# A graph layer on one core: finished rows normalised, turned and their means taken in the edge pass, turned columns stored for the feed-forward, and the mixing branch run ahead of the finishing

## The chip, the cores and the metric

One Trainium2 chip, one core. The metric is the device time of one execution in microseconds (us), the median of three runs.

## What is computed

There are 6250 nodes with 256 features and 106250 edges, sorted by destination. In the kernel's own words:

```python
xn = layernorm(x)
x1 = x + gnn(xn[src] @ W[:256] + edge_attr @ W[256:], summed per destination, times deg**-0.5)
x1 = x1 + mix(xn)                  # linear attention over 8 heads, then gelu(.. @ w1) @ w2
xf = layernorm(x1)
route = top2(softmax(mean over nodes(xf) @ Wr ..))   # one choice of two experts for all nodes
x2 = x1 + layernorm(xf + w0 * ffn[e0](xf) + w1 * ffn[e1](xf)) * gamma + beta
```

The expert choice needs the mean of `xf` over every node, so no feed-forward can begin before the last node's row is finished.

## The kernel before

The program has three parts, with the order of each engine written out by hand and semaphores between engines.

**Table.** `x` is normalised and written to the table `xn_table` in HBM (to about 107 us).

**Edge pass** (107 to 1191 us). The 106250 edges go through in 70 groups; group `t` has three steps, q = 3t, 3t+1, 3t+2, and every engine walks the same loop over q. For each step SP loads 512 edge rows (`edge_load`, L373) and POOL issues four gathers of 128 rows of `xn_table` (L540) into one of RS = 6 slots of `ring`; `strip_sums` (L826, L836) on PE turns one slot into partial sums. POOL may only gather into a slot that PE has read, so it can be at most six steps, two groups, ahead. Per group follow the copy `fl` (ACT, `evict`), its `transposes`, the copy `fl_t`, and `project` (L854, 850), and DVE adds four column strips to `acc` (`sums`, L1189).

Beside this, in steps 0 to 108, keys and values are built for 50 tiles. Then 25 chunks of 250 nodes are handled, each in two parts:

- *Mixing* of chunk c begins at step MIX[c]. At that step `turn_mix` (L906) transposes the chunk's table rows in PSUM bank `ps_xt`; ACT and DVE split them (`turned`, L635, `turned_lo`); `mix_first` (L917) one step later, `gelus` (L662) two, `mix_second` (L930) three, `mixed` (L1239) four; `store_base` (L673) on ACT's queue writes the 250 KB to `base_rows` in HBM at five. SP loads the chunk's table rows `xnr` and its rows of `x`, `xch`, in `mix_load` (L389), written in SP's loop at step MIX[c]+3; it waits there on `s_mn`, the mean of chunk c-4.
- *Finishing* of chunk c begins with group FIN[c]: `node_columns` (L946) on PE transposes its sums from `acc` into bank `ps_f`; `degree_rows`; a group later `node_rows` (L1273) on DVE adds base and sums into `xnr`, which ACT stores to `x2_rows` (`store_rows`, L689, 250 KB), and takes the statistics; `row_roots`, `row_scales`. Two groups later `mean` (L960) on PE multiplies the rows by their scales into a bank column (eight matmuls of one column) and DVE adds it to `mean_c` (`add_mean`).

The two number lists come from these lines:

```python
FIN.append(max(DONE[c] + 1, FIN[-1] + 1 if c else -(-(FOLD + 8) // TS)))
MIX = [TS * g - 3 for g in FIN]
```

FIN is 38, 39, ... 56 for chunks 0 to 18 (one chunk in every group), then 58, 60, 63, 66, 69, 71. MIX is therefore one group ahead of it for every chunk, up to 210. The last edge group is 69.

`node_columns` of chunk c waits until `node_rows` of chunk c-1 has read the bank (`s_x2`), and `mix_first` of the chunk two further follows it on PE in the same step.

**Feed-forward** (1195 to 1521 us). PE forms the logits (L1088), DVE and ACT the softmaxes, SP reads `top_i` and loads the chosen weights. SP fetches the rows back (`fetch`, L457, in two pieces each, two chunks in flight), four chunks before the weights and 21 behind them, and then stores results (`store`). ACT normalises the rows (`rows`, L742) into `xl`; PE transposes them (`turn`, L1048, four transposes) into `ps_xt`; ACT and DVE split them (`rows_hi`, `rows_lo`). PE's order is `first(c+1)` (L1056, 48 matmuls), `turn(c+2)`, `second(c)` (L1069, 48 matmuls).

Before each part's end stands `general` (L326), a branch that every engine takes or skips on the value of `ok_i`; here it is skipped.

Of the kernel before, what the change touches and what calls it, by code (L numbers as in the profile page):

```python
# [14 lines left out]
P = 128  # L15
# [37 lines left out]
XS = 4  # L53
# [8 lines left out]
MIX = [TS * g - 3 for g in FIN]  # L62
STEPS = FIN[-1] + 3
assert MIX[0] >= FOLD + 5
# [9 lines left out]
def gps_layer(nc, x, src_l, dst_l, edges, wgnn, hbias, wkv_l, wq_t, bkv_l, bq_l, kln_g, kln_b, vln_g, vln_b,  # L74
              w1, b1_l, w2, b2, wr, br, fw1, fb1_l, fw2, fb2, gamma, beta, out):
    ctx = ExitStack()
    with ctx:
# [8 lines left out]
        x2_d = nc.dram_tensor("x2_rows", [N, D], F32, kind="Internal").ap()  # L86

# [10 lines left out]
        mean_c = sb("mean_c", [P, KC])  # L98
        rt = sb("rt", [1, 16, EX])
# [35 lines left out]
        xch = sbe("xch", [TN, XS, 2, D])  # L135
        xnr = sbe("xnr", [TN, XS, 2, D])
# [75 lines left out]
        bnx = sbx("bnx", [TN, 2, 2])  # L212

# [3 lines left out]
        DEG, MEAN = 3 * P, 3 * P + 4  # L217
# [11 lines left out]
        def wide(ap, n, m):  # L229
# [17 lines left out]
        s_xk, s_bd = ([sem(f"s_{n}{u}") for u in range(XS)] for n in ("xk", "bd"))  # L247
# [10 lines left out]
        s_dc, s_yt, s_dr, s_sqd, s_nrm, s_x2, s_fs, s_fv, s_sdn, s_nrm2, s_r2, s_mn, s_mr, s_gl = (sem(f"s_{n}") for n in (  # L258
            "dc", "yt", "dr", "sqd", "nrm", "x2", "fs", "fv", "sdn", "nrm2", "r2", "mn", "mr", "gl"))
        s_xd = [sem(f"s_xd{u}") for u in range(XS)]  # L260
# [7 lines left out]
        s_xl2, s_xtp, s_xlb, s_xb, s_g2, s_od, s_rn, s_res, s_out = ([sem(f"s_{n}{u}") for u in range(2)] for n in (  # L268
            "xl2", "xtp", "xlb", "xb", "g2", "od", "rn", "res", "out"))
# [41 lines left out]
        def xslot(n):  # L311

            return n % XS

        def kv_rows(n):

            return 16 * (n // XS + 1)

        def mix_rows(c):

            return 16 * len(range(xslot(c), NT, XS)) + 32 * (c // XS + 1)
# [36 lines left out]
        def _(sp):  # L358
# [26 lines left out]
            def kv_load(n):  # L385
                wait_past(sp, s_xt, n - XS + 1)
                sp.dma_start(xnr[:, xslot(n), 0, :], table[n * TN:(n + 1) * TN, :]).then_inc(s_xk[xslot(n)], 16)

            def mix_load(c):  # L389
                pair = lambda a: a[c * CN:(c + 1) * CN, :].rearrange("(t p) d -> p t d", p=TN)  # L390
                if c < XS:
                    sp.wait_ge(s_xt, NT)
                else:
                    sp.wait_ge(s_bd[xslot(c)], 16 * (c // XS))
                    sp.wait_ge(s_xd[xslot(c)], 16 * (c // XS))
                    sp.wait_ge(s_mn, c - XS + 1)
                sp.dma_start(xnr[:, xslot(c), :, :], pair(table)).then_inc(s_xk[xslot(c)], 16)
# [18 lines left out]
            for q in range(TS * STEPS):  # L416
# [7 lines left out]
                if mix_at(q, 3) is not None:  # L424
                    mix_load(mix_at(q, 3))
# [1131 lines left out]
```

## Time and profile before

| | |
|---|---|
| median of three runs | 1524.67 us (1523.78 to 1525.86) |
| span of the profiled execution | 1520.6 us; this execution's own run time is not listed, the three runs lie 3.2 to 5.3 us above the span |
| busy in the span | PE 1146.8, POOL 945.1, DVE 707.1, ACT 503.0 us |
| chain that ended last | POOL 36%, PE 34%, issue 12%, DMA 12%, ACT 3% |
| transfers | 282.22 MB, mean 186 GB/s |

The page's busy shares average over three parts that differ. A row of a timeline reads: start in us, duration in us, engine, line, operation, what it writes <- what it reads, count, and in brackets the idle time before it and who ended it. A queue engine (SPq, ACTq) is the issue of a transfer, not the transfer.

### The profile page before, as it was taken

To read this page: it belongs to the slowest core of one execution; us is meant where nothing else is said; L and a number is where in the kernel's file an instruction comes from. 1 tells how busy PE (TensorE), PEld (TensorE's weight loads), DVE (VectorE), ACT (ScalarE), POOL (GpSimd) and SP (SyncE) were. 2 spreads that over 40 slices of the span, in tenths; PEclk is the share of its full clock that TensorE was granted. 3 is DMA by queue.
4 is the path that set the end of the run, shared out by engine and by line. 5 is a ranking of instruction groups with operands and counts; after the bars stand their busy time and mean duration, and the time that the engine had idled before them with its cause. 6 is when DMAs were issued, how large, how long until landed. Compare 5 with 4: busy or idle time off the path is not lost.

```text
span 1520.6 us, 23263 instructions
## 1 busy us (share of the span) xinstructions
PE 1146.8 (75%) x7706; PEld 873.0 (57%) x7706; DVE 707.1 (46%) x1736; ACT 503.0 (33%) x976; POOL 945.1 (62%) x1005
## 2 busy tenths in 40 slices
PE   0167767786777676767787988887578499999997
PEld 0034444454444443446665776665356499999997
DVE  7144554545454554244443444423222356666665
ACT  5511111111111111133333333222212367667764
POOL 5577777777777777777776575767772033334333
PEclk9998988888888988789888787978877699999999
DMA  9976766776667764988777677878762340000001
GB/s 262 298 246 216 221 208 208 226 220 215 210 211 227 226 208 143 284 254 250 240 243 241 207 243 220 251 235 278 239 201 75 119 136 21 23 24 20 20 24 31
DMA packets 201977, 282.22 MB, mean 186 GB/s; under 512 B 20085, under 2 KB 172891, under 8 KB 200632
## 3 DMA queue, kind: packets, MB, share of 16 engines
q1 hardware_dynamic: 149243, 159.25, 34.3%
q0 software_dynamic: 39888, 108.97, 23.3%
q10 hardware_dynamic: 12750, 12.80, 2.6%
q8 instruction: 50, 0.82, 0.2%
q14 instruction: 46, 0.37, 0.1%
HBM read 255.35 MB, written 25.60 MB: 185 GB/s over the span
## 4 chain that ended last, share of the span: by engine, by line
POOL 36%; PE 34%; issue 12%; DMA 12%; ACT 3%; DVE 2%; SPq 1%; POOLq 0%; ACTq 0%; DVEq 0%
POOL ring L540 35%; PE bank L1065 9%; PE bank L1076 9%; DMA xch<-x 8%; PE bank L850 3%; PE bank L836 3%; DMA ring<-xn_table,src_sb 3%; PE bank L966 2%; PE bank L968 2%; PE bank L927 1%; PE bank L937 1%; DMA acc<-x 1%; PE bank L914 1%; PE bank L957 1%; ACT L687 1%
## 5 line engine op out<-in xcount | busy, mean ns | idle before, releaser
L540 POOL DMA_INDIRECT ring<-xn_table,src_sb x831 | 813.7, 979 | 297.8 <-issue 246.5
L836 PE MATMUL bank<-ring,s 128*32 128x512 f32 x1662 | 260.1, 706 | 242.8 <-DMA ring<-xn_table,src_sb 233.1
L836 PEld LDWEIGHTS bank<-ring,s 128*32 128x32 f32 x1662 | 39.5, 115 | 313.4 <-issue 289.4
L850 PE MATMUL bank<-fl_t,wg 128*128 128x128 f32 x1120 | 205.9, 360 | 2.8 <-ACT fl_t L602 2.8
L850 PEld LDWEIGHTS bank<-fl_t,wg 128*128 128x128 f32 x1120 | 196.5, 272 | 3.2 <-ACT fl_t L602 3.2
L1195 DVE TENSOR_TENSOR acc<-acc,bank 128x96 f32 x277 | 70.6, 255 | 178.7 <-DVE acc L1195 104.6
L591 POOL TENSOR_TENSOR rx<-vex,half 125x2 f32<-125x2 f32 x25 | 17.7, 707 | 183.1 <-DVE nmx L1469 183.1
L1200 DVE TENSOR_TENSOR xt_lo<-bank,xt_hi 128x250 fp32r<-128x250 f32 (+1 forms) x75 | 37.9, 505 | 190.8 <-ACT xt_hi L602 190.8
L1065 PE MATMUL bank<-xf_hi,fw_hi 128*128 128x256 f32 x400 | 113.6, 284 | 9.0 <-DVE fw_lo L1495 6.0
L1448 DVE TENSOR_TENSOR h_lo<-h,h_hi 128x512 fp32r<-128x512 f32 x100 | 95.1, 956 | 51.3 <-ACT h_hi L602 50.9
L648 ACT ACTIVATE kvn<-xc 125x512 f32<-125x512 f32 x50 | 31.5, 630 | 261.8 <-DVE xc L1208 261.8
L1076 PE MATMUL bank<-fw_hi,h_hi 128*125 128x256 f32 x400 | 113.8, 284 | 0.0
L1065 PE MATMUL bank<-xf_lo,fw_hi 128*128 128x256 f32 x400 | 113.7, 284 | 0.0
L1065 PE MATMUL bank<-xf_hi,fw_lo 128*128 128x256 f32 x400 | 113.3, 283 | 0.0
L1076 PE MATMUL bank<-fw_hi,h_lo 128*125 128x256 f32 x400 | 111.7, 279 | 0.0
L1076 PE MATMUL bank<-fw_lo,h_hi 128*125 128x256 f32 x400 | 111.7, 279 | 0.0
L761 ACT ACTIVATE h<-bank,fb1c 128x256 f32<-128x256 f32 x200 | 83.5, 469 | 85.0 <-PE bank L1065 83.3
L602 ACT ACTIVATE xt_hi<-bank 128x250 fp32r<-128x250 f32 (+1 forms) x75 | 33.5, 447 | 205.3 <-PE bank L914 120.4
L844 PEld LDWEIGHTS bank<-ident,fl 128*128 128x128 f32 x280 | 32.9, 154 | 100.2 <-ACT fl L602 65.1
L1065 PEld LDWEIGHTS bank<-xf_hi,fw_hi 128*128 128x128 f32 x400 | 77.0, 193 | 9.4 <-DVE fw_lo L1495 6.1
L667 ACT ACTIVATE hm<-bank,bm 128x250 f32<-128x250 f32 x50 | 20.7, 466 | 176.7 <-PE bank L927 176.7
L1065 PEld LDWEIGHTS bank<-xf_lo,fw_hi 128*128 128x128 f32 x400 | 76.9, 192 | 0.0
(202 smaller groups left out, 2350.1 us busy)
## 6 DMA issues: line engine op xcount, KB each, us to landing
ring<-edges SPq DMA_DIRECT2D x207, 512.0 KB
ring<-xn_table,src_sb POOLq DMA_INDIRECT x831
xnr<-xn_table SPq DMA_DIRECT2D x50, 125.0 KB
xnr<-xn_table SPq DMA_DIRECT2D x25, 250.0 KB
xch<-x SPq DMA_DIRECT2D x25, 250.0 KB
base_rows<-xch ACTq DMA_DIRECT2D x25, 250.0 KB
x_rows<-xnr ACTq DMA_DIRECT2D x25, 250.0 KB
out<-res SPq DMA_DIRECT2D x25, 250.0 KB
```

The source lines that it names most:

```text
L540: pool.indirect_dma_start(out=to, out_offset=None, in_=table, in_offset=bass.IndirectOffsetOnAxis(ap=index, axis=0),).then_inc(done, 16)
L602: return nc.scalar.activation(o, i, ACT.Copy)
L648: nc.scalar.activation(kvn[:, n % 2, :], xc[:, :], ACT.Square).then_inc(s_sq, 1)
L761: nc.scalar.activation(h32[:, f, :], bank[q][:, (f % 2) * CW:(f % 2 + 1) * CW], ACT.Gelu, bias=fb1c[:, f:f + 1]).then_inc(s_gel, 1)
L836: mm = pe.matmul(ps_seg[t % 2][j * W:(j + 1) * W, :], lhsT=s32[:, t % 3, j * TS + i, :].bitcast(F32), rhs=ring[:, u, j, :], start=i == 0, ...
L844: mm = pe.transpose(ps_t[:, c * P:(c + 1) * P], fl[:, c * P:(c + 1) * P], ident[:, :])
L850: mm = pe.matmul(ps_y[:, o * P:(o + 1) * P], lhsT=wg[:, c, o * P:(o + 1) * P], rhs=fl_t[:, c, :], start=c == 0, stop=c == 3)
L1065: mm = pe.matmul(bank[q][:, (f % 2) * CW:(f % 2 + 1) * CW], lhsT=a, rhs=b, start=n == 0, stop=n == len(ops) - 1)
L1076: mm = pe.matmul(ps_o[u][0:TN, j * D:(j + 1) * D], lhsT=a, rhs=b, start=n == 0, stop=n == len(ops) - 1)
L1195: v.tensor_tensor(acc[:, :, ds(b, W)], acc[:, :, ds(b, W)], ps_y[:, 0:3 * P].rearrange("p (c n) -> p c n", c=3)[:, :, j * W:(j + 1) * W], ...
L1200: v.tensor_tensor(xt_lo[:, :, 0:width], ps_xt[:, 0:KC * width].rearrange("p (c n) -> p c n", c=KC), xt_hi[:, :, 0:width].bitcast(F32), ALU ...
L1448: v.tensor_tensor(h_lo[:, u, 2 * q:2 * q + 2, :], h32[:, 2 * q:2 * q + 2, :], h_hi[:, u, 2 * q:2 * q + 2, :].bitcast(F32), ALU.subtract).t ...
```

## The change

- MIX is no longer tied to FIN: each chunk mixes one group after the last, but not before FIN[c-6]+5. It becomes 111, 114, ... 183 without a gap. For chunks 0 to 18 these are the same numbers as before; chunks 19 to 24 mix in groups 56 to 61 instead of 57 to 70.
- `xch` has six slots instead of four, `xnr` two. `mix_load` stands at step MIX[c] in SP's loop instead of MIX[c]+3; its first load waits on `s_xt` and `s_b1`, its second (chunks from 6) on the slot's stores and `s_ne`.
- `node_rows` writes its result over the base in `xch`, no longer into `xnr`. It waits for `s_row` at `base_out(c)`, the completion of the base store, where it waited for `s_bs`, the base's computation.
- `mean` and `add_mean` are gone. In their place `norm_rows` (ACT, two activations of 125x256), `turn_rows` (PE, four transposes into `ps_xt`), `keep_turned` (ACT, two activations of 128x250 that also sum each row into `mean_p`, and a 250 KB store of 128 rows of 2000 bytes to the new HBM tensor `xt_cols`). `turn_mix` also waits for `keep_turned`. The loop has one more group (STEPS).
- One DVE reduction of `mean_p` gives `mean_c`, after the branch.
- In the feed-forward `turn` is gone; SP loads the stored columns into two buffers `xtl` (`fetch_turned`), two before the rows' fetches, the third behind all of them, the others between the result stores; `rows_hi` and `rows_lo` read `xtl`.

```diff
-MIX = [TS * g - 3 for g in FIN]
-STEPS = FIN[-1] + 3
+MIX = [TS * FIN[0] - 3]
+for c in range(1, NC):
+    MIX.append(max(MIX[-1] + TS, TS * (FIN[c - XC] + 5) if c >= XC else 0))
+STEPS = FIN[-1] + 4
...
             def mix_load(c):
-                if c < XS:
+                if c < XN:
                     sp.wait_ge(s_xt, NT)
                 else:
-                    sp.wait_ge(s_bd[xslot(c)], 16 * (c // XS))
-                    sp.wait_ge(s_xd[xslot(c)], 16 * (c // XS))
-                    sp.wait_ge(s_mn, c - XS + 1)
+                    sp.wait_ge(s_xt, NT + c - XN + 1)
+                    sp.wait_ge(s_b1, 2 * (c - XN) + 1)
...
+                if c >= XC:
+                    sp.wait_ge(s_row[xslot(c)], stored(c - XC))
+                    sp.wait_ge(s_ne, c - XC + 1)
...
-                if mix_at(q, 3) is not None:
-                    mix_load(mix_at(q, 3))
+                if mix_at(q, 0) is not None:
+                    mix_load(mix_at(q, 0))
...
+            fetch_turned(0)
+            for c in range(NC - XC, NC):
+                sp.wait_ge(s_row[xslot(c)], stored(c))
+            fetch_turned(1)
+            for u in range(2):
+                sp.wait_ge(s_te[u], 16 * len(range(u, NC, 2)))
             for c in range(AHEAD):
                 fetch(c)
...
             for c in range(AHEAD, NC):
                 fetch(c)
...
+            fetch_turned(2)
+            for c in range(NC):
+                if c + 3 < NC:
+                    fetch_turned(c + 3)
+                store(c)
...
+            def norm_rows(n):
+                c = n % NC
+                act.wait_ge(s_r2, n + 1)
+                wait_past(act, s_tr, n)
+                for j in range(2):
+                    normed = nc.scalar.activation(xle[:, j, :], xch[:, xslot(n), j, :], ACT.Identity, ...)
+                normed.then_inc(s_ne, 1)
+
+            def keep_turned(n):
+                c = n % NC
+                act.wait_ge(s_tr, n + 1)
+                wait_past(act, s_te[n % 2], 16 * (n // 2))
+                for o in range(KC):
+                    kept = nc.scalar.activation(xte[:, n % 2, o, :], ps_xt[:, o * CN:(o + 1) * CN], ACT.Copy, accum_out=mean_p[:, o, c:c + 1])
+                kept.then_inc(s_xe, 1)
+                act.wait_ge(s_xe, n + 1)
+                act.dma_start(xt_d[c, :, :].rearrange("p (o n) -> p o n", o=KC), xte[:, n % 2, :, :]).then_inc(s_te[n % 2], 16)
...
+            def turn_rows(n, turned):
+                pe.wait_ge(s_ne, n + 1)
+                pe.wait_ge(s_xlo, NT + turned)
+                wait_past(pe, s_xe, n)
+                for j in range(2):
+                    for o in range(KC):
+                        mm = pe.transpose(ps_xt[...], xle[:, j, o * P:(o + 1) * P], ident[0:TN, 0:TN])
+                mm.then_inc(s_tr, 1)
...
                 if n < NC:
-                    v.wait_ge(s_bs, n + 1)
+                    v.wait_ge(s_row[u], base_out(c))
...
-                    x2_rows = v.scalar_tensor_tensor(xnr[:, u, j, :], ps_f[0:TN, j * D:(j + 1) * D], norm[...], xch[:, u, j, :],
+                    x2_rows = v.scalar_tensor_tensor(xch[:, u, j, :], ps_f[0:TN, j * D:(j + 1) * D], norm[...], xch[:, u, j, :],
...
-            v.wait_ge(s_mr, NC)
-            v.sem_inc(s_sums, 1)
+            v.wait_ge(s_xe, NC)
+            v.tensor_reduce(mean_c[:, :], mean_p[:, :, :], AX, ALU.add).then_inc(s_sums, 1)
```

How the instructions move, at three places. In these rows a name stands for the tile, `[waits ...]` for the semaphores that the instruction waits on.

**ACT, one group in which a chunk mixes and another is finished** (group 50 or so of 70). `fl` and `fl_t` are the edge group's copies, `sdn` and `degs` the finishing's roots, `hm` the mixing's gelu. Before:

```order
L676 DMA base_rows<-xch 125x2x256 [waits s_bs]
L687 ACT_TABLE_LOAD
L687 ACTIVATE sdn<-ven 125x2 [waits s_fv]
L602 ACTIVATE fl<-bank 128x512 [waits s_tp,s_seg]
L682 ACTIVATE degs<-degs 125x2 [waits s_dr]
L602 ACTIVATE xt_hi<-bank 128x2x250 [waits s_hp,s_xt]
L602 ACTIVATE fl_t<-bank 128x512 [waits s_pj,s_tp]
L693 DMA x_rows<-xnr 125x2x256 [waits s_x2]
L667 ACT_TABLE_LOAD [waits s_hlo]
```

Changed:

```order
L728 DMA base_rows<-xch 125x2x256 [waits s_bs]
L739 ACT_TABLE_LOAD
L739 ACTIVATE sdn<-ven 125x2 [waits s_fv]
L654 ACTIVATE fl<-bank 128x512 [waits s_tp,s_seg]
L734 ACTIVATE degs<-degs 125x2 [waits s_dr]
L764 ACTIVATE xte,mean_p<-bank 128x250 [waits s_te1,s_tr]
L767 DMA xt_cols<-xte 128x500 [waits s_xe]
L654 ACTIVATE xt_hi<-bank 128x2x250 [waits s_hp,s_xt]
L654 ACTIVATE fl_t<-bank 128x512 [waits s_pj,s_tp]
L745 DMA x_rows<-xch 125x2x256 [waits s_x2]
L754 ACTIVATE xle<-xch,nmr,r 125x256 [waits s_tr,s_r2]
L719 ACT_TABLE_LOAD [waits s_hlo]
```

The kept columns and their store stand between the edge group's two copies, the normalising behind the rows' store; the base store stays where it was, behind the gelus of the next chunk.

**DVE in such a group**, at its step 0, changed:

```order
L1370 RECIPROCAL r<-sdn 125x2 [waits s_sdn]
L1372 SCALAR_TENSOR_TENSOR nmr<-mvn,r 125x2 [waits s_nrm2]
L1342 RECIPROCAL degs<-degs 125x2 [waits s_sqd]
L1344 TENSOR_TENSOR norm<-degs 125x2 [waits s_nrm]
L1352 SCALAR_TENSOR_TENSOR xch<-bank,norm,xch 125x256 [waits s_row5,s_yt,s_nrm]
L1358 BN_STATS st6n<-xch 125x6 [waits s_sdn,s_x2]
```

The order is as before; in the fifth row the wait for the base's computation (`s_bs`) has become one for its store (`s_row5`).

**PE at the end of the edge pass**, from the last edge strip on (`ring`). Before, with the rows of `mix_first` and `mix_second` beyond the first of each left out:

```order
L836 MATMUL bank<-ring,s 32x512 [waits s_gat5,s_e5]
L844 MATMUL bank<-ident,fl 128x128 [waits s_flt,s_fl]
L914 MATMUL bank<-ident,xnr 128x125 [waits s_xlo,s_xk0]
L858 MATMUL bank<-s,ones_r 128x32 [waits s_mr,s_dr,s_acc]
L850 MATMUL bank<-fl_t,wg 128x128 [waits s_flt]
L927 MATMUL bank<-xt_hi,m_hi 128x256 [waits s_hg,s_xlo]
L937 MATMUL bank<-w_hi,hm_hi 125x256 [waits s_bs,s_hlo]
L966 MATMUL bank<-r,xnr 128x1 [waits s_mr,s_r2,s_dr,s_acc]
L951 MATMUL bank<-ones,acc 125x1 [waits s_acc]
L957 MATMUL bank<-ident,acc 125x128 [waits s_x2]
L966 MATMUL bank<-r,xnr 128x1 [waits s_dr,s_acc,s_mr,s_r2]
```

Changed:

```order
L915 MATMUL bank<-ring,s 32x512 [waits s_gat5,s_e5]
L923 MATMUL bank<-ident,fl 128x128 [waits s_flt,s_fl]
L937 MATMUL bank<-s,ones_r 128x32 [waits s_dr,s_acc]
L929 MATMUL bank<-fl_t,wg 128x128 [waits s_flt]
L1030 MATMUL bank<-ones,acc 125x1 [waits s_acc,s_dr]
L1036 MATMUL bank<-ident,acc 125x128 [waits s_x2]
L1046 MATMUL bank<-ident,xle 128x125 [waits s_xe,s_xlo,s_ne]
L1046 MATMUL bank<-ident,xle 128x125 [waits s_ne,s_dr,s_xlo,s_acc,s_xe]
```

The last chunk's mixing is gone from here, and its columns follow the last projection directly.

**SP behind the weights**, at the end of the rows' fetches:

```order
L501 DMA x<-x_rows 112x2x256 [waits s_bl0]
L501 DMA x<-x_rows 13x2x256
L506 DMA xtl<-xt_cols 128x500 [waits s_xfl,s_te0]
L506 DMA xtl<-xt_cols 128x500 [waits s_xfl,s_te1]
L536 DMA out<-res 125x2x256 [waits s_res0]
```

The first `xtl` row is the load for chunk 2, the second that for chunk 3; before the change nothing stood between the last fetch and the first result store.

## Rows read from the trace of the kernel before

**Rows 1.** The page's costliest groups, POOL's gathers.

```profile
L540 POOL DMA_INDIRECT ring<-xn_table,src_sb x831 | 813.7, 979 | 297.8 <-issue 246.5
```

**Rows 2.** POOL's waits in the windows 800:900, 900:1000 and 1000:1100.

```profile
POOL ring L540 <- PE bank L836: 17.2, 5, 7.3
...
POOL ring L540 <- PE bank L836: 11.8, 5, 7.4
...
POOL ring L540 <- PE bank L836: 5.3, 1, 5.3
```

**Rows 3.** Waits of the whole span, of PE and of SP's queue.

```profile
PE bank L914 <- DMA xch<-x: 34.1, 9, 8.6
...
SPq L396 <- PE bank L968: 120.6, 15, 13.1
```

**Rows 4.** ACT's timeline: issues of the base stores, chunks 0, 2, 10, 12, 14, 18.

```profile
664.53 0.54 ACTq L676 DMA_DIRECT2D base_rows<-xch  x1
...
696.91 0.26 ACTq L676 DMA_DIRECT2D base_rows<-xch  x1
...
850.35 0.26 ACTq L676 DMA_DIRECT2D base_rows<-xch  x1
...
883.99 0.26 ACTq L676 DMA_DIRECT2D base_rows<-xch  x1
...
916.38 0.26 ACTq L676 DMA_DIRECT2D base_rows<-xch  x1
...
977.07 0.26 ACTq L676 DMA_DIRECT2D base_rows<-xch  x1
```

**Rows 5.** DMA queues, ACT's, in windows 696.9:707.4, 850.3:856.5, 883.9:893.2, 916.3:927.8 (packets, MB, share).

```profile
q10 hardware_dynamic: 255, 0.26, 6.9%
...
q10 hardware_dynamic: 255, 0.26, 19.4%
...
q10 hardware_dynamic: 260, 0.26, 7.9%
...
q10 hardware_dynamic: 255, 0.26, 6.6%
```

**Rows 6.** The chain that ended last, around 880 us: start, duration, engine, line.

```profile
875.86 1.15 PE bank L957 x4
877.54 3.52 PE bank L850 x16
881.06 2.04 PE bank L927 x12
```

**Rows 7.** Timeline, DVE in the group before, and the granted clock (window 860:880).

```profile
853.49 0.88 DVE L1287 SCALAR_TENSOR_TENSOR xnr<-bank,norm,xch 125x256 f32<-125x256 f32 x2
...
860.00:880.00 20.00, 18.28 (x117) 15.61 (x116) 7.74 (x24) 5.87 (x10) 14.31 (x15) 0.76 0.77 240
```

**Rows 8.** Timeline at the end of the edge pass, DVE and PE.

```profile
1176.92 0.26 DVE L1195 TENSOR_TENSOR acc<-acc,bank 128x96 f32 x1 [0.98 <-PE bank L850]
...
1183.05 0.59 PE L951 MATMUL bank<-ones,acc 1*125 1x1 f32 x4
...
1187.24 0.16 DVE L1307 SCALAR_TENSOR_TENSOR nmr<-mvn,r 125x2 f32<-125x2 f32 x1
...
1191.12 0.16 DVE L1316 TENSOR_TENSOR mean_c<-mean_c,bank 128x2 f32<-128x2 f32 x1 [3.73 <-PE bank L968]
...
1195.10 0.25 PE L1088 MATMUL bank<-wr_sb,mean_c 128*1 128x8 f32 x4 [4.01 <-DVEq L1390]
```

**Rows 9.** SP's timeline: fetches, the weights, fetches, the first result stores.

```profile
1202.62 1.03 SPq L469 DMA_DIRECT2D fw_st<-fw  x2
...
1207.55 36.88 SPq L461 DMA_DIRECT2D x<-x_rows  x42
```

**Rows 10.** The chain that ended last, feed-forward.

```profile
1221.95 8.19 PE bank L1065 x48
1230.57 5.60 PE bank L1076 x48
1236.17 5.65 PE bank L1065 x48
1242.25 5.59 PE bank L1076 x48
```

More of the change, by code:

```diff
@@ L52 @@
 NB = NT // BLK
-XS = 4
+XN = 2
+XC = 6
 KV0 = 2
@@ L480, in _, with store @@
                 fetch(c)
-            def store(c, u, i):
-                rows = out[ds(c * CN, CN), :].rearrange("(t p) d -> p t d", p=TN)
-                sp.wait_ge(s_res[u], i + 1)
-                sp.dma_start(rows, res[:, u, :, :]).then_inc(s_out[u], 16)
-            with sp.Fori(0, NC // 2) as i:
-                for u in range(2):
-                    store(i * 2 + u, u, i)
-            store(NC - 1, 0, NC // 2)
+            def store(c):
+                rows = out[c * CN:(c + 1) * CN, :].rearrange("(t p) d -> p t d", p=TN)
+                sp.wait_ge(s_res[c % 2], c // 2 + 1)
+                sp.dma_start(rows, res[:, c % 2, :, :]).then_inc(s_out[c % 2], 16)
+            fetch_turned(2)
+            for c in range(NC):
+                if c + 3 < NC:
+                    fetch_turned(c + 3)
+                store(c)
             sp.wait_ge(s_out[0], 16 * (NC - NC // 2))
@@ L705, in _ @@
                     store_rows(fin_at(t, 1))
+                if i == 0 and fin_at(t, 3) is not None:
+                    keep_turned(fin_at(t, 3))
+                if i == 1 and fin_at(t, 2) is not None:
+                    norm_rows(fin_at(t, 2))
                 if kv_at(q, 2) is not None:
@@ L943, in columns_free @@
                 wait_past(pe, s_dr, sum(g < t for g in FIN))
-                wait_past(pe, s_mr, sum(g + 2 < t for g in FIN))
             def node_columns(n):
@@ L979, in _ @@
                     columns_free(t)
-                    if fin_at(t, 2) is not None:
-                        mean(fin_at(t, 2))
                     if fin_at(t, 0) is not None:
@@ L1004, in _ @@
                     mix_first(mix_at(q, 1))
+                if i == 2 and fin_at(t, 2) is not None:
+                    turn_rows(fin_at(t, 2), mixes_turned(q))
             def start(k):
@@ L1082, in step @@
                     first(c + 1, 1 - u, i + u)
-                if not (fixed and c + 2 >= NC):
-                    turn(c + 2, u, i + 1)
                 second(c, u, i)
@@ L1096, in _ @@
             first(0, 0, 0)
-            turn(1, 1, 0)
             pe.wait_ge(s_w2s, 4)
```

149 lines of the change are left out of this document (76 added, 73 removed).

## The prediction

> **What bounds the kernel now.** I read three views in turn. The costliest groups show that the edge pass is POOL's: 831 gathers of 979 ns, each followed by 0.3 us in which POOL waited for nothing, are 1.28 us apiece, so a group of twelve takes 15.3 us [rows 1]. POOL's own waits then tell what the other engines cost it: it waits for PE only while chunks are mixed and finished in every group, 17.2 + 11.8 + 5.3 = 34.3 us from 800 to 1100 us [rows 2]. So work beside the edges is free as long as a group stays under 15.3 us, and costs its excess once the six slots are used up.
>
> Behind the last gather comes a serial stretch up to the feed-forward: the last chunk's mixing and finishing, the mean, the branch, the expert choice, the weights [rows 8, 9]. In the feed-forward PE has no gap: 5.65 us for `first`, 5.60 for `second`, and between the end of one and the start of the next 1242.25 - (1236.17 + 5.65) = 0.43 us, in which the four transposes of `turn` run [rows 10].
>
> The sum is made against this execution's span of 1520.6 us and carried over to the median, 1524.67, 4.1 us above it.
>
> **Part 1, the groups that mix and finish (chunks 0 to 18).** Before, the base stores of chunks 0 and 18 are issued at 664.53 and 977.07 [rows 4]: 312.5 us for 18 groups, 17.4 us each. 18 x (17.4 - 15.3) is 38 us, close to POOL's 34.3, so each us on these 18 periods is a us of the edge pass. Two things made them long. SP held the chunk loads back for a mean (120.6 us over 15 waits), and PE then waited 34.1 us over nine chunks for the rows [rows 3]. The change removes both: the load is written three steps earlier in SP's loop and waits on nothing later than the first base addition of the chunk two before, five steps ahead of its use.
>
> In their place stands one new wait. `node_rows` now overwrites the base in `xch`, so DVE must wait until the base store has *landed*, not only been computed. The store is issued late: ACT does it behind the next chunk's gelus. And PE waits on the result: `node_columns` of the next chunk needs the bank that `node_rows` reads, and behind it in PE's order stand `project` and that step's `mix_first`, which the next gelus wait for, which the next base store stands behind. That is a closed loop. Its links:
>
> - end of `mix_first` to the issue of the base store: 883.99 - (881.06 + 2.04) = 0.9 us [rows 4, 6];
> - issue to landing, L;
> - `node_rows` adds its two rows, 0.9 us [rows 7], and about 0.2 us for two semaphores;
> - PE from `node_columns` to the end of `mix_first`: 881.06 + 2.04 - 875.86 = 7.2 us [rows 6]. PE has idled before it, so I keep this duration, in which sixteen matmuls of `project` took 3.52 us; the granted clock of the stretch is 0.76, a mixture of the 1.2 and 2.4 GHz levels [rows 7].
>
> The period is 9.2 + L. For L, ACT's queue moved the 255 packets of four base stores in windows that begin at the issue and are 10.5, 6.2, 9.3 and 11.5 us long [rows 5], mean 9.4. The lower bound is 6.2; the upper is 11.5, and more if the stores queue. I take 9.5: the same transfers share the engines as before, but the chunk's loads (two of 250 KB) are now released just after `node_rows`, nearer to the next base store. The period is then 18.7 us and the 18 of them cost 18 x (18.7 - 17.4) = **+24 us**. With L = 6.2 the loop asks 15.4 and POOL sets the pace: 18 x (15.3 - 17.4) = -38, no more than -34 of it POOL's; with 11.5 it is 18 x 3.3 = +60.
>
> What else lies in these groups is covered: `mean`'s eight matmuls leave PE, four transposes come; ACT gains four activations of about 0.5 us and DVE loses a small add, all beside DVE's and PE's wait. If that cover went they would cost some 2 us a group on ACT. The 250 KB of columns per chunk go on ACT's queue between base and rows. The quickest of the four stores took 6.2 us, and three of those are 18.6 us, just the period forecast: in the sum the new store costs nothing, and if it does not fit, it lengthens L by up to 6 us, which is the second rival.
>
> The Trainium skill ("DMA: Bandwidth & Descriptors", the section on why a DMA increments its semaphore by 16) says that a transfer is spread over the largest number of engines, up to 16, that divides its outer size: 5 for the 125 rows of base and rows, 16 for the 128 of the columns. The trace agrees so far as 255 packets for 250 rows are five extra [rows 5]. By this rule the new store adds little to the five busy rings, and the second rival would be worth half the chance that I give it.
>
> **Part 2, groups 57 to 70.** Six chunks mix in groups 56 to 61 instead of up to 70. There the base has long landed when its rows are finished, POOL sets the pace, and nothing is gained before the last gather: **0**.
>
> **Part 3, from the last gather to the choice.** The last `mix_first` and `mix_second` leave the tail. Before, the last chunk's columns start at 1183.05 although the last sums were added at 1176.92 + 0.26 [rows 8]: 5.9 us. The mixing and the mean that ran between the last strips shorten what precedes it by about 3 more, partly lost again because PE, less busy, may run at the lower clock. So `node_columns` starts 8.7 us sooner. From the scales (1187.24) to the mean took 4.0 us with eight matmuls and an add; now two activations, four transposes, two activations: about 1.2 + 1.1 + 1.1 plus semaphores, 0.3 more. Then 1191.28 to 1195.10, 3.8 us, went to the branch on DVE before `s_sums` [rows 8]. On DVE it is now hidden, but PE and ACT take the same branch behind their own last work, so I count nothing. With a reserve for `s_te`, for which SP waits before the four fetches, **-9 us**.
>
> **Part 4, the feed-forward.** 22 turns behind `first(2)` leave: 22 x 0.43 = -9.5 us. But `xtl` of chunk 2 is loaded only behind all 21 fetches of rows, which two-in-flight take 36.88 us [rows 9], a pace that nothing here changes. Before, `first(2)` began at 1236.17, 28.6 us after those fetches began (1207.55). Now it needs their end (36.9), the load's landing (3 us, from the 1.8 us between fetches and two in flight) and two splits (1.3 us with a semaphore): 41.2. PE, in order, waits 12.6 us. Restarting costs too: `first` at 1221.95 took 8.19 instead of 5.65 after a short idle [rows 10]; I take 2.5. Later loads are issued between the result stores, eight us before use, and hide. Sum: -9.5 + 12.6 + 2.5 = **+5.6**, say +6. If the load were in time it would be -9.5.
>
> Sum: +24 + 0 - 9 + 6 = +21: a span of 1541.6, a time of **1546 us**.
>
> **Rivals.**
> *The landing is short, the removed load wait counts (faster).* If L stays under about 7.5 us (one of four stores had 6.2), the loop is at most 16.7 and the loads' wait is gone: 18 x -0.7 to the full -34 us; with -9 and +6 the time is 1509 down to 1488, 1509 the likelier. For it: the 34.1 us of PE waits are real, SP will no longer bunch its loads. Against: three of four stores took over 9 us, and the loop needs the mean. The loop is as long as the old period at L = 8.2. Chance 0.2.
> *The stores queue up.* Three stores per period in one queue and loads beside them lift L to 12 or more: period 21.2, 18 x 3.8 = +68 us, 1590. Chance 0.12.
> *The columns of chunk 2 are not late*, because the fetches run faster with less beside them: part 4 is -9.5, all else as forecast, 1530. Chance 0.08.
> *The new wait just replaces the old*, L from 7.5 to 8.7, the period about 17.4 as before: -9 + 6, 1522. Chance 0.12; it falls on both sides of no change.
> The forecast, L between 8.7 and 10.7, has 0.48.
>
> **How the numbers follow.** A measurement of this kernel can tell 0.2%, 3 us, from no change. Faster takes the first rival, 0.2, and a third of the fourth, 0.04; within 3 us takes 0.05 of the fourth; the rest, 0.71, is slower. The range runs from 1509 to 1582: it leaves out the full gain and the worst of the queueing.
>
> **What the changed profile would show.** Right: PE's wait on `xch<-x` gone; DVE idle in front of L1352 for some 6 us a time, released by the base store or unnamed; a base store every 18 to 19 us while chunks mix; POOL's waits on PE grown to 50 to 60 us; the logits' matmul (L1155) about 9 us sooner behind the last gather; one gap of 12 us in the feed-forward before its third `first`, waiting for `xtl`, then 11.25 us a chunk instead of 11.69. Wrong: base stores every 15 to 17 us, or no such gap.

## The result and the profile after

The changed kernel takes **1540.4 us** (median of five runs, 1534.94 to 1542.25) against 1524.67 before: 1.0098 of its time, 95% interval 1.007 to 1.0126. It is slower, 5.6 us under the forecast. The profiled execution has a span of 1540.1 us, 19.5 more than before. Of the last version's four executions, one (1527.7 us, at a granted clock of 0.72 instead of 0.87) was disturbed and is left out.

The page, where it answers to the table of before:

```profile
span 1540.1 us, 22636 instructions
...
PE 1093.5 (71%) x7306; PEld 825.4 (54%) x7306; DVE 701.8 (46%) x1712; ACT 547.7 (36%) x1126; POOL 943.7 (61%) x1005
...
q10 hardware_dynamic: 16350, 19.20, 3.6%
...
POOL 32%; PE 28%; DMA 23%; issue 12%; DVE 2%; SPq 1%; ACT 1%; DVEq 0%; ACTq 0%; POOLq 0%
POOL ring L592 32%; DMA base_rows<-xch 14%; PE bank L1134 9%; PE bank L1145 8%; PE bank L929 5%; DMA ring<-edges 3%; DMA x<-x_rows 2%; PE bank L1007 2%; DMA acc<-x 2%; DMA ring<-xn_table,src_sb 2%; PE bank L1036 2%; PE bank L915 1%; PE bank L937 1%; DVE xch L1352 1%; ACT hm L719 1%
```

PE lost 53 us of work, and the kernel got slower: a transfer, the base store, now makes 14% of the chain that ended last. Where it stands there, in the chain of one group (start, duration, what):

```profile
885.13 12.45 DMA base_rows<-xch
...
898.64 1.22 PE bank L1036 x4
899.85 0.53 PE bank L937 x3
900.39 2.75 PE bank L929 x16
903.14 1.42 PE bank L1007 x12
...
904.95 0.47 ACT hm L719
...
905.45 11.57 DMA base_rows<-xch
```

That is the loop of the forecast, link by link: store, node rows, `node_columns` (L1036), `project` (L929), `mix_first` (L1007), gelu, next store. The waits of the whole span (us in total, times, longest), then POOL's in the windows 800:900, 900:1000 and 1000:1100 of [rows 2], then SP's queue, whose wait answers to the one of [rows 3]:

```profile
DVE xch L1352 <- DMA base_rows<-xch: 155.5, 19, 9.5
...
PE bank L1036 <- DVE xch L1352: 98.2, 18, 6.8
...
POOL ring L592 <- PE bank L915: 72.8, 26, 6.2
```

```profile
POOL ring L592 <- PE bank L915: 21.3, 5, 5.1
...
POOL ring L592 <- PE bank L915: 22.3, 5, 5.4
...
POOL ring L592 <- PE bank L915: 12.5, 3, 6.2
```

```profile
SPq L435 <- DVE xch L1296: 253.8, 22, 14.4
```

PE's wait for `xch<-x` is gone as foretold; SP is not held for a mean any more, but longer than before, 253.8 us against 120.6, for the base additions of two chunks before. POOL's waits on PE rose from 34.3 to 56.1 us in these windows. The end of the edge pass and the feed-forward, from the timeline (PE, SP) and the chain:

```profile
1204.70 1.07 PE L1046 MATMUL bank<-ident,xle 125*128 125x125 f32 x4 [3.75 <-ACT xle L754]
...
1209.93 0.25 PE L1155 MATMUL bank<-wr_sb,mean_c 128*1 128x8 f32 x4 [4.16 <-issue]
...
1222.90 35.59 SPq L501 DMA_DIRECT2D x<-x_rows  x42
1258.60 0.82 SPq L506 DMA_DIRECT2D xtl<-xt_cols  x2
```

```profile
1258.60 3.41 DMA xtl<-xt_cols
1262.03 0.63 ACT xf_hi L654
...
1263.46 7.66 PE bank L1134 x48
1271.13 5.59 PE bank L1145 x48
1276.72 5.65 PE bank L1134 x48
```

The time in sections, taken from POOL's gathers (twelve a group), the logits' matmul and the starts of `first`:

| section | before | changed | difference |
|---|---|---|---|
| start to first gather of group 36 | 612.6 | 613.5 | +0.9 |
| groups 36 to 55 (one chunk mixed and finished in each from 38) | 309.5 | 335.3 | **+25.8** |
| groups 55 to 61 (six chunks mix here only in the changed kernel) | 105.1 | 111.6 | +6.5 |
| group 61 to the last gather | 124.6 | 123.9 | -0.7 |
| last gather to the logits | 43.3 | 25.6 | **-17.7** |
| logits to the third `first` | 41.1 | 53.5 | **+12.5** |
| third `first` to the end | 284.4 | 276.6 | -7.8 |

They add up to the 19.5 of the spans. What the table can't tell is why a base store takes 11 us to land, and whether the kernel before was held by SP's waits, as the forecast read it. The experiments go after these two.

### The profile page after: what moved, and what is told of

Its sections match the earlier page's. It is cut to its first block, busy times and chain, and to the rows that moved or that the text cites. A ratio compares the mean times of both kernels' runs of the same rounds, so it can differ in the third digit from the quotient of the medians.

```text
span 1540.1 us, 22636 instructions
## 1 busy us (share of the span) xinstructions
PE 1093.5 (71%) x7306; PEld 825.4 (54%) x7306; DVE 701.8 (46%) x1712; ACT 547.7 (36%) x1126; POOL 943.7 (61%) x1005
## 3 DMA queue, kind: packets, MB, share of 16 engines
q10 hardware_dynamic: 16350, 19.20, 3.6%
## 4 chain that ended last, share of the span: by engine, by line
POOL 32%; PE 28%; DMA 23%; issue 12%; DVE 2%; SPq 1%; ACT 1%; DVEq 0%; ACTq 0%; POOLq 0%
POOL ring L592 32%; DMA base_rows<-xch 14%; PE bank L1134 9%; PE bank L1145 8%; PE bank L929 5%; DMA ring<-edges 3%; DMA x<-x_rows 2%; PE bank L1007 2%; DMA acc<-x 2%; DMA ring<-xn_table,src_sb 2%; PE bank L1036 2%; PE bank L915 1%; PE bank L937 1%; DVE xch L1352 1%; ACT hm L719 1%
## 5 line engine op out<-in xcount | busy, mean ns | idle before, releaser
L915 PE MATMUL bank<-ring,s 128*32 128x512 f32 x1662 | 251.0, 674 | 220.8 <-DMA ring<-xn_table,src_sb 205.1
L929 PE MATMUL bank<-fl_t,wg 128*128 128x128 f32 x1120 | 219.9, 377 | 19.7 <-ACT fl_t L654 19.7
L929 PEld LDWEIGHTS bank<-fl_t,wg 128*128 128x128 f32 x1120 | 210.3, 289 | 21.1 <-ACT fl_t L654 21.1
L643 POOL TENSOR_TENSOR rx<-vex,half 125x2 f32<-125x2 f32 x25 | 17.7, 707 | 188.3 <-DVE nmx L1521 188.3
L1145 PE MATMUL bank<-fw_lo,h_hi 128*125 128x256 f32 x400 | 111.6, 279 | 0.0
L1036 PE MATMUL bank<-ident,acc 128*125 128x128 f32 x100 | 28.3, 432 | 98.2 <-DVE xch L1352 98.2
L1352 DVE SCALAR_TENSOR_TENSOR xch<-bank,norm,xch 125x256 f32<-125x256 f32 x50 | 21.9, 479 | 155.7 <-DMA base_rows<-xch 155.5
L1134 PEld LDWEIGHTS bank<-xf_hi,fw_hi 128*128 128x128 f32 x400 | 77.7, 194 | 24.6 <-ACT xf_hi L654 13.8
```

Of the source, the lines that this page charges most:

```text
L915: mm = pe.matmul(ps_seg[t % 2][j * W:(j + 1) * W, :], lhsT=s32[:, t % 3, j * TS + i, :].bitcast(F32), rhs=ring[:, u, j, :], start=i == 0, ...
L929: mm = pe.matmul(ps_y[:, o * P:(o + 1) * P], lhsT=wg[:, c, o * P:(o + 1) * P], rhs=fl_t[:, c, :], start=c == 0, stop=c == 3)
L1036: mm = pe.transpose(ps_f[0:TN, j * D + o * P:j * D + (o + 1) * P], acc[:, o, a:a + TN], ident[:, :])
L1134: mm = pe.matmul(bank[q][:, (f % 2) * CW:(f % 2 + 1) * CW], lhsT=a, rhs=b, start=n == 0, stop=n == len(ops) - 1)
L1145: mm = pe.matmul(ps_o[u][0:TN, j * D:(j + 1) * D], lhsT=a, rhs=b, start=n == 0, stop=n == len(ops) - 1)
L1352: x2_rows = v.scalar_tensor_tensor(xch[:, u, j, :], ps_f[0:TN, j * D:(j + 1) * D], norm[:, 2 * c + j:2 * c + j + 1], xch[:, u, j, :], ALU. ...
```

## The experiments

Each kernel was timed with the kernel before beside it; a ratio is to those times. Two numbers are read from the timelines of every one: the **period**, the mean distance of the base stores of chunks 0 to 18, and **L**, the mean of chunks 0 to 17 from a base store's issue to the first row that `node_rows` adds behind it, which is the landing plus 0.1 us wherever DVE waited for it.

One distance must be left out where MIX is tied to FIN. There nobody mixes in the group behind chunk 18, so its store stands behind no gelus and comes early. In the kernel before:

```profile
971.10 0.26 ACTq L676 DMA_DIRECT2D base_rows<-xch  x1
...
977.07 0.26 ACTq L676 DMA_DIRECT2D base_rows<-xch  x1
```

The 17.4 us of the prediction count these 6.0 us in; the other seventeen distances of the kernel before are 18.0 us on the average. For the tied kernels the period below is that of chunks 0 to 17. In the changed kernel it makes little difference (19.5 or 19.6), since chunk 19 mixes right behind.

### Is it the landing? The store earlier, or rows in a buffer of their own

```diff
+                if mix_at(q, 5) is not None:
+                    store_base(mix_at(q, 5))
                 if mix_at(q, 2) is not None:
                     gelus(mix_at(q, 2))
...
-                if mix_at(q, 5) is not None:
-                    store_base(mix_at(q, 5))
```

> The changed kernel with one thing moved: ACT issues the base store of a chunk ahead of the next chunk's gelus instead of behind them, so some 10 us sooner; every wait stays. Theory A (the landing of the base store closes the loop of 19.5 us per group): DVE's wait on base_rows falls from 155 to under 30 us, the base stores of chunks 0 to 18 come every 15.5 to 16.8 us, POOL's waits on PE fall from 72.8 to under 40 us, time 1495 to 1512. Rival B (the edge pass is longer because of the added column stores and because SP holds edge loads back behind the chunk loads): DVE's wait falls, but the period stays above 18.5 us, POOL still waits over 60 us, time 1533 to 1542.

Measured: 1521.87 us (ratio 0.9982, 0.9962 to 1.0001), 18 us better than the change and in the range of neither theory. DVE's wait for the landing fell from 155.5 to 63.1 us, but the period only from 19.5 to 17.9. A new wait came up on PE:

```profile
PE bank L915 <- DMA ring<-edges: 74.2, 18, 8.2
...
DVE xch L1352 <- DMA base_rows<-xch: 63.1, 12, 8.8
```

The second kernel adds the rows into a buffer `xr` of their own, so that nobody waits for the base store at all (`node_rows` waits for `s_bs` again, and for the rows' store of the chunk two before).

```diff
-                    v.wait_ge(s_row[u], base_out(c))
+                    v.wait_ge(s_bs, n + 1)
...
-                    x2_rows = v.scalar_tensor_tensor(xch[:, u, j, :], ...
+                    x2_rows = v.scalar_tensor_tensor(xr[:, n % 2, j, :], ...
```

> The changed kernel, but the finished rows go into two buffers of their own instead of over the base, and DVE waits for the base's computation only, as before the change. Theory A: as the early store or a little better, DVE's wait on base_rows is 0, POOL's waits on PE under 40 us, time 1492 to 1512. Rival B: no DVE wait, but the period stays above 18.5 us, time 1533 to 1542.

Measured: 1524.16 us (0.9994, 0.997 to 1.0018), again between the two ranges, period 18.0. With no wait for the landing anywhere, the edge loads are late instead:

```profile
PE bank L916 <- DMA ring<-edges: 89.3, 18, 9.9
POOL ring L593 <- PE bank L916: 53.0, 27, 5.7
```

The new wait cost what lies above a period of 18; both kernels stopped at a second limit that the forecast didn't have, and 18.0 is also the period of the kernel before. That it lies in the transfers is a guess so far, from PE's now waiting for loads.

### The wait alone, in the kernel before

```diff
                 if n < NC:
                     v.wait_ge(s_bs, n + 1)
+                    v.wait_ge(s_bd[u], 16 * (n // XS + 1))
```

> The kernel before with one wait added and nothing else: node_rows also waits until the chunk's base store has landed. Theory A: base stores of chunks 0 to 18 every 18.7 to 20.5 us (17.4 without the wait), POOL's waits on PE 60 to 90 us instead of 38, time 1548 to 1575. Rival B: the wait is covered by the waits for the chunk loads that this kernel has anyway, time 1522 to 1531.

Measured: 1524.62 us (0.9986, 0.9955 to 1.0016), no change. The wait is there and long, and PE's wait for the chunk's rows shrank from 34.1 us [rows 3] to 12.0:

```profile
DVE xnr L1288 <- DMA base_rows<-xch: 116.0, 21, 8.7
...
PE bank L914 <- DMA xch<-x: 12.0, 5, 3.5
```

L is 9.4 here (chunks 0 to 16) and the period 17.9, against 18.0 without the wait. So the forecast's landing (9.4 on the average of four stores) was that of the kernel *before*; with it the loop closes at just the old period. In the changed kernel L is 11.2. What adds nearly 2 us?

### The third store, and the loads' place

> The change, with the store of the turned columns issued on ACT's queue behind the rows' store of the same group instead of 3.5 us behind the base store and ahead of the rows. In the kernel before, a wait of DVE for the landed base store cost nothing, its issue to landing was about 8 us; in the changed kernel it is 11 us. Theory C (the third store, issued while the base is under way, is what lengthens the landing): the time from the base store's issue to DVE's first row falls to 8 to 9.5 us, a group from 19.5 to 17.5 to 18.2 us, DVE's wait for base_rows from 155 us to below 110, the time by 22 to 35 us, to 1505 to 1518 us. Theory L (the chunk loads, released nearer to the base store, are what lengthens it): nothing of that moves, 1537 to 1543 us, the period 19.3 to 19.6.

```diff
+                if i == 1 and fin_at(t, 3) is not None:
+                    store_turned(fin_at(t, 3))
                 if i == 1 and fin_at(t, 2) is not None:
                     norm_rows(fin_at(t, 2))
```

Measured: 1560.32 us (1.0226, 1.0184 to 1.0267), period 20.5, L 12.0: worse, by 20 us. Neither theory had that. Behind the rows' store the columns stand just in front of the chunk loads and the next base store.

The next kernel takes the store's bytes away instead: 16 of 128 rows.

```diff
-                act.dma_start(xt_d[c, :, :]..., xte[:, n % 2, :, :])...
+                act.dma_start(xt_d[c, 0:16, :]..., xte[0:16, n % 2, :, :])...
```

> The change with the store of the turned columns cut to 16 of its 128 rows (31 KB instead of 250 KB a chunk); the feed-forward's loads of columns read a stretch of xn_table of the same size instead, so its traffic stays and its output is another. It prices the third store. By the wait added to the kernel before, the landing was 9.2 us, in the change 11.2, with the loads moved back 10.0. Theory C (the new store's bytes lengthen the landing by 1 to 2 us): from issue to first row 9.2 to 10.2 us, a group 17.4 to 18.5 us, the time 1508 to 1526 us. Rival (a store on all sixteen engines adds little to the five crowded ones): 10.8 us or more, 19.1 us or more a group, 1533 us or above.

Measured: 1540.34 us (1.0109, 1.0068 to 1.0149), period 19.5, L 11.4, DVE's wait 156.1 us. Seven eighths of the new store's bytes weigh nothing. And the small store itself, from its issue to landing (last number, median us), was hardly faster than the full one, for which the page of the changed kernel lists 8.6:

```profile
xt_cols<-xte ACTq DMA_DIRECT2D x25, 31.2 KB, 7.9
```

A landing under this load is thus mostly time behind other transfers. Then the loads' place, back at step MIX+3:

```diff
-                if mix_at(q, 0) is not None:
-                    mix_load(mix_at(q, 0))
+                if mix_at(q, 3) is not None:
+                    mix_load(mix_at(q, 3))
```

> The change, with the chunk's loads back where they stood in SP's loop, three steps later, everything else kept (six base buffers, no wait for a mean). Theory L: the landing falls from 11 to 8 to 9.5 us, and a group from 19.5 to below 18.5 us, unless the load is then late for turn_mix; the time falls by 10 to 30 us. Theory C: the landing stays at 11 us, the period at 19.3 or more, the time is 1537 us or above, and PE's wait for the chunk's rows comes back as it was before (30 us or more), since the load has less lead.

Measured: 1521.35 us (0.998, 0.9957 to 1.0004), 19 us better than the change. L 10.0, period 18.2, POOL's waits 50.0 us. So it is the loads' place that lengthens the landing by more than half of the 2 us. In the changed kernel SP's loads of a chunk stand behind the base addition of two chunks before and go out 16 us behind one base store, 3.7 us ahead of the next (901.75 and 905.45 in the group shown); three steps later they go out 2 to 10 us behind a base store. Whether the distance itself counts is not shown: SP's wait for base additions (253.8 us) is gone from its list too, and with it the times of the edge loads moved.

The packets of ACT's queue in the traces tell where in the landing the time goes. In us after the issue of a base store, means of chunks 0 to 17:

| kernel | its first row's packet | its last row's packet | between |
|---|---|---|---|
| changed | 4.4 | 10.5 | 6.1 |
| thin columns | 4.6 | 10.7 | 6.1 |
| columns behind the rows | 5.0 | 11.2 | 6.3 |
| loads late | 2.9 | 9.3 | 6.4 |
| before, with the wait | 3.0 | 8.6 | 5.5 |

What the loads' place adds is time before the first packet.

### What the transfers stop at: all rows' transfers in two pieces

The Trainium skill ("DMA: Bandwidth & Descriptors", the section on why a DMA increments its semaphore by 16) lets the outer size choose how many engines a transfer uses, 5 for 125 rows. By this rule a piece of 112 rows has sixteen, one of 13 rows thirteen. The row fetches of the feed-forward are already written so.

```diff
+PARTS = ((0, 112), (112, TN))
...
-                act.dma_start(base_d[...], xch[:, xslot(c), :, :]).then_inc(s_row[xslot(c)], 16)
+                for a, z in PARTS:
+                    act.dma_start(base_d[...][a:z], xch[a:z, xslot(c), :, :]).then_inc(s_row[xslot(c)], 16)
```

and the same for the rows' store and both chunk loads; the counts waited for double.

> The change, with every transfer of 125 rows to and from the chunk buffers (table rows, x rows, base store, rows store) written as two of 112 and 13 rows, as the row fetches of the feed-forward already are. Theory R (every variant has stopped at 17.4 to 18 us a group because the 125-row transfers share five of sixteen queues' engines with gathers and edges, 850 KB or so a group on them): the base store lands in 5 to 8 us, DVE's wait for it falls from 155 us to below 60, PE's wait for edges stays below 20, a group takes 15.5 to 16.8 us, POOL's waits on PE fall from 73 to below 35, and the time falls by 40 to 65 us, to 1475 to 1500 us. Rival (the floor lies in the sum of all traffic or in PE, not in how rows are spread): the landing stays at 9 us or more, the period above 17.5, the time above 1515 us; the additional issues on SP and ACT may even cost a few us.

Measured: **1481.19 us** (0.9701, 0.9664 to 0.9738), 59 us better than the change. L 6.0, period 15.5, which is POOL's own. Of its page, ACT's queue and the chain; then, of its waits, the one for the landing:

```profile
q10 hardware_dynamic: 17550, 19.21, 3.9%
...
POOL 48%; PE 24%; issue 16%; DMA 7%; DVE 2%; ACT 1%; SPq 1%; DVEq 0%; ACTq 0%; POOLq 0%
```

```profile
DVE xch L1358 <- DMA base_rows<-xch: 50.9, 19, 3.5
```

The stretch from 670 to 970 us (busy us of PE, PEld, DVE, ACT and POOL with counts; then PE clock, DMA share, GB/s), in this kernel

```profile
670.00:970.00 300.00, 238.28 (x1669) 173.92 (x1670) 145.51 (x437) 146.69 (x302) 229.31 (x233) 0.88 0.92 286
```

and in the changed one:

```profile
670.00:970.00 300.00, 198.30 (x1345) 149.79 (x1337) 113.88 (x351) 117.21 (x240) 190.96 (x198) 0.84 0.77 234
```

The sixteen engines together were busy 0.77 of the time, while DVE waited 123.5 of these 300 us for one store after the other; spread, they are at 0.92 and move 286 GB/s instead of 234. The counts of ACT's queue agree with the Trainium skill's rule: 15,700 pieces of data (12,500 of base and rows, 3,200 of the columns) and, by one more packet per engine and transfer, 50 x 5 + 25 x 16 = 650 make the 16,350 of the changed kernel; with 50 x (16 + 13) + 25 x 16 = 1850 they make 17,550 here. The traces hold just 650 and 1850 packets of 4 bytes in this queue. Of one base store's packets, 4 to 8 overlap at the most in the changed kernel and 9 to 20 here; the first starts 2.0 us after the issue instead of 4.4, and the last 3.2 us behind it instead of 6.1. That the five engines were full is argued, since no view shows one engine alone; and no run cut the rows in two without more engines, so the pieces' own part isn't told apart. POOL's waits on PE from 600 to 1150 us fell from 71.0 to 2.7 us.

Is it the store's own rows, or the crowd? The same with the base store alone in two pieces:

> The change with only the base store in two pieces (112 and 13 rows); loads and rows' store stay whole. Theory R1 (a store is slow because its own 250 rows of 1 KB go out over five engines, some 50 each): from issue to the first added row 6 to 8 us instead of 11.2, a group 16 to 17 us, the time 1495 to 1510 us, most of what the full split gave (1481). Theory R2 (it is slow because the five engines are crowded with the loads, the rows' store and gathers, and a transfer ends with its slowest engine, which is still one of the five): 9 to 10.5 us, a group 17.5 to 18.8, the time 1515 to 1532 us.

Measured: 1498.0 us (0.9819, 0.9783 to 0.9855), L 7.3, period 16.8, all in the ranges of R1. The store's own spread is worth 42 of the 59 us; what is left is a shorter wait for the landing and again late edge loads:

```profile
DVE xch L1354 <- DMA base_rows<-xch: 76.0, 19, 5.8
...
PE bank L917 <- DMA ring<-edges: 63.5, 16, 7.0
```

### The split in the kernel before

The same four transfers, nothing of the change.

> The kernel before, with its own 125-row transfers (chunk loads, base store, rows store) in two pieces of 112 and 13 rows, and nothing of the change. It tells what the change is worth once the transfers are spread. Theory F (all 17.4 us periods were the crowded rows' transfers, and what is left of the change is its end: 18 us less from the last gather to the logits, 12 us of stall against 8 us of shorter chunks): the mixing groups run at POOL's 15.3 to 15.8 us, POOL's waits on PE fall from 34 us to below 8, the time to 1485 to 1500 us, so that the change with the same split (1481) is 5 to 18 us better. Rival (SP's waits for the mean and the late loads held the kernel before by themselves): the period stays above 16.5 us, the time above 1505 us, and the change is worth over 24 us here.

Measured: **1485.44 us** (0.9771, 0.9721 to 0.982), period 16.0; POOL's groups 36 to 55 take 15.2 us each instead of 16.3. SP is held for the mean nearly as long as before, 104.1 us against 120.6 [rows 3], and it does not matter: there is no wait of PE for the chunk's rows left in the span, and POOL waits 1.8 us for PE from 600 to 1150 us, instead of 36.0. SP's queue over the span, then POOL in that window:

```profile
SPq L397 <- PE bank L973: 104.1, 14, 8.5
```

```profile
POOL ring L543 <- PE bank L841: 1.8, 6, 0.3
```

So the 34 us that POOL lost in these groups before the change were the slow rows' transfers, not SP's waits: groups 36 to 61 take 34.5 us less, and the rest of the 38 us lies mostly behind the last gather. Which of the four transfers it was isn't told apart here. With the split in both, the change is worth 4 us by the medians (1485.44 to 1481.19) and 11 by the ratios, with intervals that overlap.

### The two ends of the change: running ahead, and the late columns

```diff
-    MIX.append(max(MIX[-1] + TS, TS * (FIN[c - XC] + 5) if c >= XC else 0))
+    MIX.append(TS * FIN[c] - 3)
```

> The change with its MIX list tied to FIN as before (chunks 19 to 24 mix in groups 57 to 70); all else of the change kept. It prices the running ahead alone. Theory T (the tail got 17.7 us shorter between last gather and logits mostly because no mixing stands among the last groups' strips and projections on PE): from the last gather to the logits 33 to 40 us instead of 25.6, the edge pass unchanged before it (last gather at 1180 to 1188), the time 1548 to 1556 us. Rival (the mean folded into the edge pass and the shorter chain behind the last rows gave most of it): 26 to 30 us, the time 1540 to 1545 us.

Measured: 1545.77 us (1.015, 1.0106 to 1.0194). From the last gather (1170.8) to the logits 38.7 us instead of 25.6, as Theory T had it, with a time 2 us under its range; but its last gather is 13.5 us sooner than in the changed kernel, where it should have been the same. Groups 55 to 61 take 101.4 us instead of 111.6: mixed there with a store of 11 us in the loop, the six chunks cost 10 us, and save 13 behind the last gather, of which 3.4 are a wait that only the tied kernel has: its last rows wait for the last chunk's landed base. The medians, 5.4 us apart, point the same way, but the intervals overlap.

```profile
1209.50 0.25 PE L1155 MATMUL bank<-wr_sb,mean_c 128*1 128x8 f32 x4 [3.51 <-issue]
```

The late columns, with the load for chunk 2 issued after the eighth fetch of rows:

```diff
             for c in range(AHEAD, NC):
                 fetch(c)
+                if c == AHEAD + 3:
+                    fetch_turned(2)
```

> The changed kernel with the load of chunk 2's columns put behind the eighth of the 25 row fetches instead of behind all of them. Theory: PE's third first block starts 28 to 30 us after the bulk of the fetches begins (it was 40.6 us in the changed kernel), time 11 to 15 us shorter, 1525 to 1530, edge pass unchanged. Rival: the stall is the restart and the traffic of the fetches themselves, the block still starts 36 us or later, time 1535 to 1541.

Its times scattered (1505.3, 1530.0, 1530.4 and one of 3256.5 us), so that they give no ratio and the gain in time stays unproven; the stall is read from the profile, of the run of 1530.0. From the logits at 1211.23 to the third `first` at 1252.0 it takes 40.8 us instead of 53.5, before it was 41.1. The stall is gone, and nothing else moved (period 19.5, last gather 1184.5).

```profile
1211.23 0.25 PE L1156 MATMUL bank<-wr_sb,mean_c 128*1 128x8 f32 x4 [4.02 <-issue]
...
1224.33 9.54 SPq L501 DMA_DIRECT2D x<-x_rows  x8
1233.98 0.35 SPq L506 DMA_DIRECT2D xtl<-xt_cols  x1
```

### Together

The change with the split, the base store ahead of the gelus and the columns early:

> The split of e7 with the base store ahead of the gelus (e1) and the columns of chunk 2 fetched four rows into the fetches (e3). Theory R: the wait for the landing is gone altogether and so is the stall in the feed-forward: period 15.3 to 16.3 us, from the last gather to the logits about 26 us, from the logits to the third first 41 us, 1460 to 1485 us. Rival (a floor elsewhere): a period above 17.2 us, 1500 us or more, that is no better than the store issued early and the columns fetched early together, about 1509 us by adding their gains.

Measured: **1465.1 us**, the median of three runs, 1462.7 to 1473.3 (0.9614, 0.9547 to 0.9682), the best of all: 75 us under the change, 60 under the kernel before, and 20 under the kernel before with the split, whose interval doesn't touch this one; that of the changed kernel with the split alone does. Its profiled span is 1463.3; no wait for a landed base is left in its list; 24.7 us from the last gather to the logits, 40.5 from there to the third `first`. The landing's loop is still in the program; at 15.5 a group it no longer decides.

## Why the prediction was right, and where not

**The loop** is what happened. L and the period of all variants:

| kernel | L | period | period - L |
|---|---|---|---|
| before, with the wait | 9.4 | 17.9 | 8.5 |
| changed | 11.2 | 19.5 | 8.3 |
| columns behind the rows | 12.0 | 20.5 | 8.5 |
| thin columns | 11.4 | 19.5 | 8.1 |
| loads late | 10.0 | 18.2 | 8.2 |
| base store split | 7.3 | 16.8 | 9.5 |
| all split | 6.0 | 15.5 | 9.5 |

In the first five the rest of the loop is the same to 0.4 us; the forecast had 9.2 for it, 0.9 too much. In the last two it has slack, and POOL or the edge loads set the period.

**Part 1, "I take 9.5".** Mis-sized: L is 11.2. The forecast named what would lengthen it (the loads nearer to the next base store) and took nothing for it; the run with the loads moved back gives 1.2 us for that. Of the 1.8 us by which L lies above the kernel before with the wait, 1.4 pass before the store's first packet. The two errors of the loop, +1.7 and -0.9, leave 19.5 instead of 18.7 between base stores. That +24 still came out close to the 25.8 us that groups 36 to 55 took longer is luck, because the old period was misread as well: 17.4 holds the one distance of 6.0, and the other seventeen are 18.0. Counted so, the loop cost 17 x (19.6 - 18.0) = 27 us, which fits the 25.8; the forecast's own 18.7 against 18.0 would have given some 12.

**"The change removes both", SP's wait for a mean and PE's wait for the rows.** This step failed as a reading of the kernel before. With the four transfers spread over more engines the wait on the mean stays (104.1 us), PE no longer waits for the rows and POOL runs at its own pace; so it was slow transfers that made the groups long, not SP's being held. And SP's waits were not removed but replaced (253.8 us). The first rival, which set a gain of up to 34 us on these waits, was therefore never to be had by this change: not even the kernel that waits for no landing and no mean got below 18.0 us a group, the old period.

**The rule on engines**, from the Trainium skill, was used in the forecast only to halve a rival, and there it held: the bytes of the 128-row store weigh nothing (thin columns, 1540.34 against 1540.4), though its place does. What the rule says of the *other* four transfers, that each leans on five engines, points at what the runs with the split showed to be the bound of these groups in both kernels. It was at hand and not followed to its end.

**Part 2, "0".** +6.5 from group 55 to 61. POOL sets the pace from 62 on, but the six chunks moved into groups 56 to 61 run through the same loop.

**Part 3, "-9".** -17.7. The term that was mis-sized is the start of the last chunk's columns, 8.7 us sooner by the forecast and 17.0 by the traces: 31.2 us behind the last gather before, 24.6 in the kernel with MIX tied back, 14.2 in the changed one. So 10.4 are the mixing that left the tail, and 6.6 what else left it, such as the mean's matmuls and add; the estimate of "about 3" for what ran between the last strips was too low. How the 6.6 divide was not tried. From the scales to the logits it takes 6.9 us instead of 7.9, where the forecast had 0.3 more.

**Part 4, "+6".** +4.7: the stall +12.5 with 12.6 foretold, `first` at the restart 7.66 us with 2.0 over instead of 2.5, the turns -9.8 with -9.5 foretold. The run with the early columns takes the stall away and nothing else.

Sum: 33 - 18 + 5, where +24, 0, -9 and +6 stood. The span came out 1.5 us under the forecast's only because parts 1 and 2, 9 us too low, and part 3, 9 us too high, cancelled, which is luck too; the other 4.1 us of the 5.6 are that the median lies 0.3 us above the profiled span here, and not 4.1 as before.

## What to carry to other kernels

A wait that replaces a "computed" by a "landed" puts the landing into whatever loop the buffer's bank and the queue order close; write the loop out and time each link, in the state of transfers that the change itself brings. When a wait sits behind a load, ask first why the load is slow: here two pieces of 112 and 13 rows instead of one of 125 were worth 38 us in the kernel before and 59 in the changed one, more than three times the 16 to 19 us that moving or removing waits gave there. A mean DMA share of 0.77 does not tell over how many engines a transfer goes; here the packet counts did. And before a mean distance is multiplied, look at the single distances: one of 6.0 us among eighteen hid 0.6 us a group.

## What the runs showed of the hardware

- A store of 31.2 KB landed in 7.9 us, one of 250 KB from the same place in 8.6: under this load a landing is queueing, hardly size. With the rows' transfers split the 250 KB store took 5.5 us. A base store in the changed kernel spends 4.4 of its 11.2 us before its first packet.
- From 670 to 970 us the split moved 85.7 MB in 65,918 packets, the changed kernel 70.1 MB in 52,039: more of both.
- Moving a 250 KB store from 3.5 us behind the base store to just behind the rows' store cost 20 us, though cutting seven eighths of it at its old place gained nothing. Why the place weighs more than the bytes stays open; so does the last 0.6 us of L between the kernel with the loads late (10.0) and the kernel before with the wait (9.4), though it lies between the first and the last packet (6.4 and 5.5 us), not before the first.
